# Packed edge counts: the fields read as 16-bit halves, sums kept in fp32

**Profile.** How to read it: one execution, slowest core, us unless ns; L and a number is a source line. 1 busy time by engine, 2 the same in 40 slices (tenths; PEclk the granted TensorE clock), 3 DMA queues, 4 the chain that set the end, 5 groups by cost and what they waited for, 6 DMA issues and landing times.

```text
span 970.2 us, 14981 instructions
## 1 busy us (share of the span) xinstructions
PE 949.4 (98%) x5293; PEld 847.9 (87%) x5293; DVE 709.1 (73%) x1350; ACT 494.5 (51%) x825; POOL 14.2 (1%) x30
## 2 busy tenths in 40 slices
PE   9888899999999999999999999999999999999997
PEld 8787698888888888888888888888888888888886
DVE  8899765777777776777677767777677777786764
ACT  7463364455555545545554554555455545555551
POOL 1000400000000000000000000000000000000000
PEclk9999999999999999999999999999999999999999
DMA  4400036222222232232222222222223222222201
GB/s 100 122 1 1 1 85 154 86 87 87 88 75 78 67 85 86 86 86 74 77 68 83 86 86 86 83 68 70 81 86 86 86 83 68 74 78 86 86 22 54
DMA packets 54782, 74.06 MB, mean 76 GB/s; under 512 B 3212, under 2 KB 36108, under 8 KB 54629
## 3 DMA queue, kind: packets, MB, share of 16 engines
q1 hardware_dynamic: 54754, 73.70, 25.8%
HBM read 72.41 MB, written 1.28 MB: 76 GB/s over the span
## 4 chain that ended last, share of the span: by engine, by line
PE 85%; DVE 9%; DMA 3%; POOL 1%; ACT 1%; issue 1%; SPq 0%; DVEq 0%; ACTq 0%
PE y_ps L1072 15%; PE y_ps L1073 15%; PE y_ps L1074 15%; PE r_ps L1072 13%; PE r_ps L1074 13%; PE r_ps L1073 13%; DMA w_raw<-in_w 2%; DVE oh_src L675 2%; DVE oh_dst L679 2%; POOL wb_lo L366 1%; DVE count L730 0%; DVE ex_sl L708 0%; DVE hg_lo L720 0%; DVE s_lo L923 0%; DVE stats L759 0%
## 5 line engine op out<-in xcount | busy, mean ns | idle before, releaser
L1072 PE MATMUL y_ps<-w_hi,h_hi 128*125 128x512 f32 x640 | 252.4, 394 | 1.6 <-DVE h_lo L929 1.6
L1073 PE MATMUL y_ps<-w_lo,h_hi 128*125 128x512 f32 x640 | 252.1, 394 | 0.0
L1074 PE MATMUL y_ps<-w_hi,h_lo 128*125 128x512 f32 x640 | 251.7, 393 | 0.0
L929 DVE TENSOR_TENSOR h_lo<-g,h_hi 128x314 fp32r<-128x314 f32 (+1 forms) x192 | 114.1, 595 | 143.6 <-ACT h_hi L530 143.6
L1074 PEld LDWEIGHTS y_ps<-w_hi,h_lo 128*125 128x125 f32 x640 | 118.8, 186 | 29.6
L1072 PEld LDWEIGHTS y_ps<-w_hi,h_hi 128*125 128x125 f32 x640 | 119.1, 186 | 11.3 <-DVE h_lo L929 2.1
L1073 PEld LDWEIGHTS y_ps<-w_lo,h_hi 128*125 128x125 f32 x640 | 118.8, 186 | 9.1
L1072 PE MATMUL r_ps<-s_hi,wt_hi 128*128 128x314 f32 x372 | 114.7, 308 | 0.9 <-DVE u L1007 0.9
L1074 PE MATMUL r_ps<-s_hi,wt_lo 128*128 128x314 f32 x372 | 115.2, 310 | 0.0
L1073 PE MATMUL r_ps<-s_lo,wt_hi 128*128 128x314 f32 x372 | 114.1, 307 | 0.0
L530 ACT ACTIVATE h_hi<-g 128x314 fp32r<-128x314 f32 (+1 forms) x192 | 106.5, 555 | 6.9
(11 more groups left out here) (160 smaller groups left out, 1550.6 us busy)
## 6 DMA issues: line engine op xcount, KB each, us to landing
w_raw<-in_w SPq DMA_DIRECT2D x128, 512.0 KB, 3.7
b_all<-in_b SPq DMA_DIRECT2D x1, 1920.0 KB
acc<-in_x SPq DMA_DIRECT2D x1, 1200.0 KB
out_x<-acc SPq DMA_DIRECT2D x5, 240.0 KB
w_raw<-in_w_gnn SPq DMA_DIRECT2D x1, 1024.0 KB, 11.8
xn<-in_a_vec SPq DMA_DIRECT2D x2, 240.0 KB
xn<-in_b_w SPq DMA_DIRECT2D x1, 240.0 KB
b_all<-in_b SPq DMA_DIRECT2D x1, 80.0 KB
```

The lines of the kernel that those rows point to most:

```text
L929: dve.tensor_tensor(h_lo[q % 2][:, tile, cols], g[:, tile, cols], h_hi[q % 2][:, tile, cols].bitcast(F32), ALU.subtract).then_inc(h_ready, 1)
L1072: pe.matmul(out_ap, lhs[0], rhs[0], start=start, stop=False, skip_group_check=onto)
L1073: pe.matmul(out_ap, lhs[0], rhs[1], start=False, stop=False, skip_group_check=onto)
L1074: return pe.matmul(out_ap, lhs[1], rhs[0], start=False, stop=stop, skip_group_check=onto)
```

**Old kernel.**

| what | value |
|---|---|
| median of 3 runs | 971.29 us (971.11 to 973.39) |
| profiled execution, its own time | 972.09 us |
| its span in the trace | 970.2 us |
| busy: TensorE matmul, weight load | 949.4 us (98%), 847.9 us (87%) |
| busy: VectorE, ScalarE, GpSimd | 709.1 us (73%), 494.5 us (51%), 14.2 us (1%) |
| chain that ended last, by engine | PE 85%, DVE 9%, DMA 3%, POOL 1%, ACT 1%, issue 1% |
| granted TensorE clock, mean | 0.996 |

**Task.**

```python
def reference(x, src, dst, W, b_w, a, b_a, rw, rb, w1, b1, w2, b2):   # x (625, 512), 10000 edges
    h = layernorm(x) @ W + b_w
    e = leaky_relu((h @ a[:512])[dst] + (h @ a[512:])[src] + b_a, 0.2)
    w = exp(e)
    alpha = w / segment_sum(w, dst)[dst]
    x = x + segment_sum(alpha[:, None] * h[src], dst)
    # feed-forward: 8 leaves of a soft tree, 512 -> 2048 -> 512 each, weighted by leaf probability
    y = layernorm(x)
    return x + sum_e leaf_e(y) * (gelu(y @ w1[e] + b1[e]) @ w2[e] + b2[e])
```

**Patch.** ScalarE's copy out of PSUM multiplies by 16 (`1 << (16 - 12)`) on the way to int32, so that the upper field fills the upper 16 bits and the lower field, times 16, the lower 16 bits. VectorE reads the halves as unsigned 16-bit values, every second one. `count` is fp32. In the first group only the lower half is written to `count` (times 1/16); the upper half stays in `packed`, which now has two buffers, and is read from there by the second group's addition. In the second and third group the lower half is scaled and added by one instruction, and the upper half is added as it is.

```diff
-            count = sb(gnn, "count", [TB, NB, 2, OW], I32)
+            count = sb(gnn, "count", [TB, NB, 2, OW])
-            packed = sb(gnn, "packed", [TB, NB, OW], I32)
-            count_dn = sb(gnn, "count_dn", [TB, NB, OW], I32)
+            packed = [sb(gnn, f"packed{i}", [TB, NB, OW], I32) for i in range(2)]
...
-                if jb == 0 and gr == 1:
-                    act.wait_ge(up_ready, NB)
-                    act.wait_ge(dn_ready, NB)
                 if jb == 0 and gr == 2:
                     act.wait_ge(up_added, NB)
-                act.activation(packed[:, jb, :], y_ps[0:TB, jb, 0:OW], ACT.Copy).then_inc(packed_ready, 1)
+                act.activation(packed[gr % 2][:, jb, :], y_ps[0:TB, jb, 0:OW], ACT.Copy,
+                               scale=float(1 << (16 - FIELD_BITS))).then_inc(packed_ready, 1)
...
-            def lower_count(gr, jb):
+            def field(gr, jb, upper):
+                return packed[gr % 2][:, jb, :].bitcast(U16).rearrange("p (n f) -> p f n", f=2)[:, upper, :]
+            def lower_count(jb):
+                dve.wait_ge(packed_ready, jb + 1)
+                dve.tensor_scalar(count[:, jb, 0, :], field(0, jb, 0), 1.0 / (1 << (16 - FIELD_BITS)), None,
+                                  ALU.mult).then_inc(dn_added, 1)
+            def add_lower(gr, jb):
                 dve.wait_ge(packed_ready, NB * gr + jb + 1)
-                low = count[:, jb, 0, :] if gr == 0 else count_dn[:, jb, :]
-                dve.tensor_scalar(low, packed[:, jb, :], int(FIELD) - 1, None, ALU.bitwise_and).then_inc(dn_ready, 1)
-            def upper_count(gr, jb):
-                up = count[:, jb, 1, :] if gr == 0 else packed[:, jb, :]
-                dve.wait_ge(dn_ready, NB * gr + jb + 1)
-                dve.tensor_scalar(up, packed[:, jb, :], FIELD_BITS, None, ALU.logical_shift_right).then_inc(up_ready, 1)
...
+                dve.wait_ge(dn_added, NB * (gr - 1) + jb + 1)
+                dve.scalar_tensor_tensor(count[:, jb, 0, :], field(gr, jb, 0), 1.0 / (1 << (16 - FIELD_BITS)),
+                                         count[:, jb, 0, :], ALU.mult, ALU.add).then_inc(dn_added, 1)
+            def add_upper(gr, jb):
+                dve.wait_ge(packed_ready, NB * gr + jb + 1)
+                if gr == 2:
+                    dve.wait_ge(up_added, jb + 1)
+                dve.tensor_tensor(count[:, jb, 1, :], field(0, jb, 1) if gr == 1 else count[:, jb, 1, :],
+                                  field(gr, jb, 1), ALU.add).then_inc(up_added, 1)
...
-            def add_lower(gr, jb):
-                dve.wait_ge(dn_ready, NB * gr + jb + 1)
-                dve.tensor_tensor(count[:, jb, 0, :], count[:, jb, 0, :], count_dn[:, jb, :],
-                                  ALU.add).then_inc(dn_added, 1)
-            def add_upper(gr, jb):
-                dve.wait_ge(up_ready, NB * gr + jb + 1)
-                dve.tensor_tensor(count[:, jb, 1, :], count[:, jb, 1, :], packed[:, jb, :],
-                                  ALU.add).then_inc(up_added, 1)
...
-            unpack(0)
+            for jb in range(NB):
+                lower_count(jb)
...
-            unpack(1)
             for jb in range(NB):
                 add_lower(1, jb)
...
-            lower_count(2, 0)
-            upper_count(2, 0)
             add_lower(2, 0)
             add_upper(2, 0)
             exp_max(4)
             for jb in range(NB):
-                if jb + 1 < NB:
-                    lower_count(2, jb + 1)
                 if jb == 1:
                     dve.wait_ge(oh_used, sum(GROUPS))
                 if jb >= 1:
                     weights_lo(jb - 1)
                 if jb + 1 < NB:
-                    upper_count(2, jb + 1)
                     add_lower(2, jb + 1)
                     add_upper(2, jb + 1)
                 weights(jb)
```

More of the change, by code:

```diff
@@ L22 @@
 I32 = mybir.dt.int32
+U16 = mybir.dt.uint16
 P = 128
@@ L203, in gnn_ffn_kernel @@
         oh_used = sem("oh_used")
-        up_ready = sem("up_ready")
-        dn_ready = sem("dn_ready")
         up_added = sem("up_added")
@@ L680, in one_hot_step @@
                                       ALU.is_equal, ALU.mult).then_inc(oh_ready, 1)
-            def lower_count(gr, jb):
-                dve.wait_ge(packed_ready, NB * gr + jb + 1)
-                low = count[:, jb, 0, :] if gr == 0 else count_dn[:, jb, :]
-                dve.tensor_scalar(low, packed[:, jb, :], int(FIELD) - 1, None, ALU.bitwise_and).then_inc(dn_ready, 1)
-            def upper_count(gr, jb):
-                up = count[:, jb, 1, :] if gr == 0 else packed[:, jb, :]
-                dve.wait_ge(dn_ready, NB * gr + jb + 1)
-                dve.tensor_scalar(up, packed[:, jb, :], FIELD_BITS, None, ALU.logical_shift_right).then_inc(up_ready, 1)
[L694 to L698, removed]
+            def field(gr, jb, upper):
[5 more added lines that the diff above has]
+            def add_lower(gr, jb):
+                dve.wait_ge(packed_ready, NB * gr + jb + 1)
+                dve.wait_ge(dn_added, NB * (gr - 1) + jb + 1)
[7 more added lines that the diff above has]
+                                  field(gr, jb, 1), ALU.add).then_inc(up_added, 1)
             def scores(b):
@@ L813, in weights @@
                 dve.wait_ge(up_added, NB + jb + 1)
-                dve.wait_ge(dn_added, NB + jb + 1)
+                dve.wait_ge(dn_added, 2 * NB + jb + 1)
                 w = ex_lin[:, jb, :].rearrange("p (f n) -> p f n", f=2)
@@ L821, in weights_lo @@
                                   ALU.subtract).then_inc(attn_lo_ready, 1)
-            dve.wait_ge(dn_added, NB)
-            lower_count(2, 0)
-            upper_count(2, 0)
             add_lower(2, 0)
```

**Effect.** Change in run time: -0.54%.

The changed kernel takes 967.07 us (median of 6 runs, 965.44 to 968.16). The kernel before, timed beside it, takes 972.36 us (6 runs, 971.11 to 973.40). The ratio is 0.9946, 95% interval 0.9933 to 0.9960, which is 5.3 us less (3.9 to 6.5 us). The profiled executions differ by less: spans of 970.2 and 966.3 us, 3.9 us apart.

What follows compares the result with a forecast made beforehand. The prediction took VectorE to set the end where the change acts, with the feed-forward part starting when the graph part is done. Savings of 2.3 + 1.0 + 0.7 = 4.0 us gave 967.3 us, between 965.7 and 969.6 us.

Steps and rivals of the forecast that it cites:

- VectorE sets the end in the graph part: Graph part, 60 to 99 us: the chain of waits runs through VectorE's one-hot rows, unpacking and additions; its savings reach the end.
- The first group is worth nothing: First group's unpacking: five shifts go, but VectorE then waits 3.60 us for a DMA, so nothing is gained.
- The second group is worth 2.3 us: Second group: five ANDs and five shifts go, 2.32 us of VectorE without a gap, so 2.3 us are gained.
- The third group is worth 1.0 us ahead of the first weights, and 0.7 us in the loop: Third group: two ANDs and two shifts ahead of the first weights give about 1.0 us, three later turns 0.7 us.
- The loop's 0.7 us: Next three turns of the third group: the AND sits in a gap, the shift is on the path; 3 x 0.24 us.
- The first term: Third group ahead of the first weights: two ANDs and two shifts go, 0.24 us from shift to addition; about 1.0 us.
- Additions that read 16-bit halves take as long as before: VectorE's additions: ten passes of 314 columns in the second group stay at 0.40 us each.
- The rival: 20 additions: 16-bit reads beside fp32 halve VectorE's rate, 6.6 us lost against 4.0 gained, 973.9 us; slower by over 0.3%: 0.04.
- Half a microsecond may go either way by waits that shift: Whole kernel: shifting waits may move the forecast time by half a microsecond in either direction.
- more might be kept by TensorE or by transfers: TensorE, or transfers of the feed-forward part, may keep more of the saving; no figure given.
- TensorE's slack in the loop: Third group's loop: TensorE has little slack and may keep a few tenths of a microsecond of the saving.
- The sum: Whole kernel: 2.3 + 1.0 + 0.7 = 4.0 us saved, so 967.3 us.

**Why the prediction came out.**

The main cause of the shorter time is that 25 short VectorE instructions are gone, of which the ten of the second group and seven of the ten of the third stood on the path (three ANDs of the third lay in a gap, and the first group's five shifts stood ahead of a longer wait). Between the first instruction on the second group's counts and the last low part of the attention weights, with the clock at 2.4 GHz in both, the kernel before needs 35.55 us and the changed one 31.28 us: 4.27 us (one execution of each, both with matmuls that nobody reads in TensorE's waits, which kept its clock up; without them the kernel before needs the same 35.55 us).

- **VectorE sets the end in the graph part.** Right for the kernel before. With the five ANDs and five shifts put back in the second group alone the kernel took 969.15 us, and with those of the third group alone 968.39 us, against 967.07 us without either. Beside the kernel before that is 0.9977 (0.9967 to 0.9987) and 0.9965 (0.9952 to 0.9978) against 0.9946 (0.9933 to 0.9960): clear of noise for the second group, while for the third the intervals overlap and the 1.88 us below comes from the stages of single traces. After the change VectorE has hardly any lead left: even at full clock TensorE's last counting matmul ends at 86.25 us (80.63 + 5.62), and the first low part, which waits for it, starts at 86.47 us. By our estimate from these rows, less VectorE work between the last one-hot rows and the first weights would gain about 0.2 us more.
- **The first group is worth nothing.** Right: VectorE's wait for the DMA grew from 3.60 to 5.05 us and the next one-hot rows start at 37.36 us in both. The scaled read of every second 16-bit value takes 1.24 us for five, no longer than the AND.
- **The second group is worth 2.3 us.** Right: the stage grows by 2.33 us (33.61 against 31.28 us) when they are put back.
- **The third group is worth 1.0 us ahead of the first weights, and 0.7 us in the loop.** The loop's 0.7 us is right: turns went from 3.35 to 3.12 us, three of them. The first term was a little small. Each pair of AND and shift took 0.60 us from the AND's start to the addition's, not twice 0.24 us, since the shift waits for the AND to finish; with TensorE at full clock the first low part starts 1.24 us earlier beside the second group's share. Put back alone, the whole third group costs 1.88 us (33.16 against 31.28 us).
- **Additions that read 16-bit halves take as long as before.** Right: 2.06 us for five, before and after. The rival, half the rate and 973.9 us, is out. (Its 0.33 us more for each addition stands in no row; by the 0.40 us from one addition to the next, twice the time would be at most 0.40 us more.) The Trainium skill (VectorE: DVE Perf Modes, "Mode 2×_2P — use both read ports for one tensor") states that an operation with one tensor source can process two elements per cycle, also in fp32, and one with two tensor sources can't do so this way. This trace agrees as to which of the two is faster, though not by a full factor of two: 314 columns take 0.25 us in a tensor-scalar operation and 0.41 us in an addition (1.24 and 2.06 us for five), whether they are read as int32 or as 16-bit halves.
- **"Half a microsecond may go either way by waits that shift."** This step failed in its size: it was 1.5 us each way. The prediction added that more might be kept by TensorE or by transfers, without a figure; it named TensorE's slack in the loop, and not its clock. In the kernel before TensorE stood 4.44 us before step 16, the clock fell right behind that, and at half clock steps 16 and 17 filled the time: only 0.40 us was left to wait before the last two steps, which ran at full clock. VectorE was the slower one all the while, so that fall cost nothing (the stage is 35.55 us with it and without). In the changed kernel the first wait is 1.74 us and the clock stays up; then TensorE waits 2.06 us, the clock falls, and the last two steps run at half clock. VectorE's first low part waits for them, which costs 1.51 us. The kernel before has a fall near 120 us, in the first matmuls of the feed-forward part, that the changed one has not: 1.53 us. In the profiled pair the two cancel, which is luck. Why the fall lands where it does is not shown: with only the third group's ANDs and shifts put back, the wait before step 16 was 2.11 us and the clock fell behind that one, off the path.
- **The sum.** Forecast 4.0 us; 4.27 us by the stages, less 0.3 us for a transfer that took longer, 3.9 us by the spans; 5.3 us by the medians of runs (3.9 to 6.5 us). That the predicted 967.3 us lies 0.2 us from the measured 967.07 us is partly luck: it was counted down from 971.29 us, and the kernel before measured 972.36 us beside the changed one, and 971.44 us in 21 further runs. Against those 21 the changed kernel is 4.4 us shorter, so much of the rest between 4.3 and 5.3 us may be scatter of the kernel before.

What stays open is that rest, and with it the spread of 2 to 4 us between runs of one kernel. The clock seems to have a part in it: three runs of the changed kernel with a mean clock of 0.998 took 965.4 to 966.0 us, three with 0.994 took 968.1 to 968.2 us. It is not the whole cause: with TensorE kept busy in four waits four runs at 1.000 still took 965.1 to 967.2 us, and runs of the kernel before took 969.9 us at 0.993 and 973.0 us at 0.995. In six traces the end comes 816.9 to 817.0 us after the arrival of one load, and the transfers that end with it took 14.50 to 15.81 us from trace to trace; both traces with matmuls that nobody reads have the long ones (15.57 and 15.81 us). In these traces the length of that load adds directly to the span. Whether it makes the spread of the other runs, and what makes it vary, was not tried.

**What to carry to other kernels.**

Price the removal of an instruction by the distance from its start to the next one's on the path, and not by the time of one alone: where the removed instructions depended on each other, the wait between them goes too (0.60 us for a pair whose members cost 0.24 us each in a row). When VectorE gets faster in a stage where TensorE waits for it, read the granted clock of the next stage as well: in the profiled execution with a wait of 4.44 us shortened to 1.74 us the clock fell behind the next wait instead, and that was on the path. One trace does not settle this, as the same program part fell elsewhere in another (behind a first wait of 2.11 us). And look for the single transfer that a whole part hands over through: its length is added to whatever was saved, and it may vary by more than the change is worth.

**What the runs showed of the hardware that was not expected.**

- **The clock after a wait is not a function of the wait.** TensorE's waits of 1.66 us before 118.8 us (kernel before) and 1.67 us before 116.1 us (changed) are alike. After the first it ran at 0.50, after the second at 1.00. In the changed kernel it also fell at about 105 us with no wait listed, behind 20 matmuls of 2 columns each; behind the same 20 matmuls in the kernel before it stayed at 1.00. The two waits and the first matmuls behind them, before:

```profile
118.82 0.62 PE L1080 MATMUL r_ps<-ident,xn 125*128 125x125 f32 x4 [1.66 <-ACT xt_raw L400]
119.77 0.57 PE L1072 MATMUL r_ps<-xt_hi,wb_hi 128*128 128x314 f32 x1 [0.33 <-issue]
```

After:

```profile
116.11 0.62 PE L1065 MATMUL r_ps<-ident,xn 125*128 125x125 f32 x4 [1.67 <-ACT xt_raw L398]
117.06 0.38 PE L1057 MATMUL r_ps<-xt_hi,wb_hi 128*128 128x314 f32 x1 [0.33 <-issue]
```

The Trainium skill (TensorE: Matmul & The Clock Gate, "What's actually happening") gives 1.2 GHz as the state of an idle array and 2.4 GHz as that of a busy one. The two levels agree with these traces (0.50 and 1.00), and with unused matmuls in the waits the level stayed at 1.00 in both profiled executions.
- **Matmuls that nobody reads won nothing that could be measured.** In four of TensorE's waits they took 1.48 us off the way to the transfer in the changed kernel and 1.70 us (137.11 - 135.41) in the kernel before, and the transfer behind took 0.6 and 1.2 us longer (15.57 against 14.96 us, 15.81 against 14.64 us); the medians are 967.10 against 967.07 us, and 970.76 against 971.44 us. In two of the six runs of the changed kernel they did not keep the mean clock at 1.000.
- **The integer addition was no faster than the fp32 one.** The int32 sum of 314 columns ran as a custom operation over 628 16-bit values, at the same 2.06 us for five.
